# A windowed attention whose loop body handles one sequence instead of two, with values from a copy of the shifted tokens

**Profile.** How to read it: one execution, slowest core, us unless ns; L and a number is a source line. 1 busy time by engine, 2 the same in 40 slices (tenths; PEclk the granted TensorE clock), 3 DMA queues, 4 the chain that set the end, 5 groups by cost and what they waited for, 6 DMA issues and landing times.

```text
span 3895.4 us, 154438 instructions
## 1 busy us (share of the span) xinstructions
PE 3662.7 (94%) x61895; PEld 2380.8 (61%) x61911; DVE 2985.2 (77%) x5780; ACT 2416.5 (62%) x5284; POOL 2591.7 (67%) x2645
## 2 busy tenths in 40 slices
PE   8999989999999999999999999999999999999899
PEld 5665756666556666566666466666566665566664
DVE  6886768878678788687878688787787886777785
ACT  7885766666556666466666366665466664566673
POOL 4552347878558788377778287786487784677782
PEclk9999999999999999999999999999999999999999
DMA  2000000000000000000000000000000000000000
GB/s 76 0 0 1 0 1 3 3 8 3 23 3 3 3 8 3 24 3 3 8 3 3 23 3 3 9 3 3 23 3 3 8 3 24 2 3 8 3 3 23
DMA packets 12263, 32.63 MB, mean 8 GB/s; under 512 B 2397, under 2 KB 6665, under 8 KB 10897
## 3 DMA queue, kind: packets, MB, share of 16 engines
q1 hardware_dynamic: 11664, 23.36, 1.7%
HBM read 21.26 MB, written 2.10 MB: 6 GB/s over the span
## 4 chain that ended last, share of the span: by engine, by line
PE 78%; issue 4%; POOL 2%; ACT 1%; DVE 1%; POOLq 0%; ACTq 0%; DVEq 0%
PE banks L1372 19%; PE banks L1433 18%; PE banks L1415 9%; PE banks L1379 9%; PE banks L1452 7%; PE banks L1352 6%; PE banks L1391 4%; PE banks L1361 3%; POOL w_t L1239 1%; PE banks L1473 1%; PE banks L1340 1%; PE banks L1294 0%; PE banks L1332 0%; POOL w_t L1246 0%; DVE w_t L1570 0%
## 5 line engine op out<-in xcount | busy, mean ns | idle before, releaser
L1570 DVE TENSOR_TENSOR w_t<-banks,w_tab 128x512 f32<-128x512 f32 x1536 | 973.5, 675 | 119.1 <-ACT w_sq L1744 116.8
L1239 POOL TENSOR_TENSOR w_t<-w_t 128x512 f32<-128x512 f32 x768 | 982.6, 1280 | 101.6 <-DVE w_t L1570 101.6
L1372 PE MATMUL banks<-w_qk,w_xs 128*128 128x512 f32 x1512 | 854.8, 649 | 129.7 <-issue 122.0
L1744 ACT ACTIVATE w_sq<-banks 128x512 f32<-128x512 f32 x768 | 459.0, 598 | 722.3 <-PE banks L1372 697.9
L1433 PE MATMUL banks<-w_vo,w_xs 128*32 128x256 f32 x12288 | 819.0, 381 | 0.0
L1433 PEld LDWEIGHTS banks<-w_vo,w_xs 128*32 128x32 f32 x12288 | 448.7, 111 | 184.9 <-issue 6.5
L1379 PEld LDWEIGHTS banks<-ident,w_t 128*128 128x128 f32 x3072 | 386.6, 146 | 244.6 <-issue 243.4
L1574 DVE TENSOR_REDUCE w_ss<-w_sq 128x16 f32<-128x1024 f32 x384 | 468.4, 1220 | 82.1 <-ACT w_sq L1744 56.7
L1379 PE MATMUL banks<-ident,w_t 128*128 128x128 f32 x3072 | 478.5, 280 | 14.3 <-POOL w_t L1246 12.5
L1255 POOL TENSOR_TENSOR w_pr<-w_fold,w_keep 128x512 f32<-128x512 f32 x384 | 453.6, 1181 | 0.5
L1778 ACT ACTIVATE w_us<-banks 128x512 f32<-128x512 f32 x768 | 415.1, 585 | 48.0 <-PE banks L1433 47.7
(11 more groups left out here) (215 smaller groups left out, 5587.4 us busy)
## 6 DMA issues: line engine op xcount, KB each, us to landing
w_qk<-w_qk_in SPq DMA_DIRECT2D x6, 1024.0 KB, 4.8
w_v<-w_v_in SPq DMA_DIRECT2D x6, 512.0 KB, 5.8
w_o<-w_o_in SPq DMA_DIRECT2D x6, 512.0 KB, 6.4
m_w<-m_w_in SPq DMA_DIRECT2D x6, 342.0 KB
xT<-x_in SPq DMA_DIRECT2D x4, 512.0 KB, 5.9
out<-kept SPq DMA_DIRECT2D x8, 256.0 KB, 2.0
m_w<-m_w_in SPq DMA_DIRECT2D x6, 171.0 KB
r_tab<-r_tab_in SPq DMA_DIRECT2D x1, 512.0 KB
```

What stands on the lines that cost most here:

```text
L1239: nc.gpsimd.tensor_tensor(half, half, t2[b][:, i * C:(i + 1) * C], ALU.add).then_inc(S[added], 1)
L1372: nc.tensor.matmul(banks[:, i, :], x[:], wqk[:, i * INNER + hh * C:i * INNER + (hh + 1) * C], start=True, stop=True).then_inc(S["qk"], 1)
L1570: nc.vector.tensor_tensor(turned, source, table.unsqueeze(1).broadcast_to([P, HALF, 2, WD // 2]), ALU.mult).then_inc(S[name], 1)
L1744: nc.scalar.activation(sq[:, i].rearrange("p h d -> p (h d)"), banks[:, i, :], ACT.Square)\
```

**Old kernel.**

| what | value |
|---|---|
| PE (TensorE matmul) busy | 3662.7 us, 94% of the span |
| DVE, POOL, ACT busy | 2985.2, 2591.7, 2416.5 us |
| chain that ended last | PE 78%, issue 4%, POOL 2% |
| PE idle before the projection L1372, ended by "issue" | 122.0 us, 38 times |
| ACT copy into `xs`, L1739 | 384 times, mean 304 ns |
| DVE guard, L1577 | 384 times, mean 591 ns |
| instruction queue of the DMA | 533 packets, 8.73 MB |

**Reference program.**

```python
x = shift_tokens(x)            # the upper 64 features come from the token before
q, k, v = split(x @ Wqkv)      # 16 heads of 64
q = l2norm(q) * q_scale        # t / maximum(norm(t), 1e-12)
k = l2norm(k) * k_scale
q, k = rotary(q), rotary(k)    # with a scale for each position
# windows of 32 tokens; a query sees itself and the 32 tokens before it
attn = softmax(mask(8 * q @ k.T))
x = x + (attn @ v).reshape(b, n, 1024) @ Wo
```

**Change tried.** The loop body becomes one sequence (four steps) and runs 13 trips; behind it four steps are written out instead of eight. The ring `xs` shrinks to two tiles. ScalarE copies each tile of `xs` into a second pair of tiles, `xv`, once in two steps, and the value matmuls read that copy. The guard ahead of the logarithm becomes a maximum with a tensor that holds 1e-24 everywhere. The rest of the diff drops the index `k` of the sequence in the pair.

```diff
-    xs = [sb(f"w_xs{t}", [P, P]) for t in range(2 * TILES)]
+    xs = [sb(f"w_xs{t}", [P, P]) for t in range(TILES)]
+    xv = [sb(f"w_xv{t}", [P, P]) for t in range(TILES)]
+    floor = sb("w_floor", [P, 2 * HALF])
...
-        for i in range(begun, RING):
-            one(i % STEPS, i // STEPS, i // STEPS, lambda lag: lag <= i)
-        with eng.Fori(1, B // 2 - 1) as pair:
-            for k in range(2):
-                for j in range(STEPS):
-                    one(j, k, pair * 2 + k, lambda lag: True)
-        for k in range(2):
+        for i in range(begun, 2 * STEPS):
+            one(i % STEPS, i // STEPS, lambda lag: lag <= i)
+        with eng.Fori(2, B - 1) as seq:
             for j in range(STEPS):
-                one(j, k, B - 2 + k, lambda lag: True, k == 1)
+                one(j, seq, lambda lag: True)
+        for j in range(STEPS):
+            one(j, B - 1, lambda lag: True, True)
...
+                            pe.wait_ge(S["kept"], passed(tiles(layer, j, seq, 2)))
...
-                        x, half = xs[at(j, k, 3, RING) // 2], (j - 3) % 2
+                        x, half = xv[at(j, 3, STEPS) // 2], (j - 3) % 2
...
-                nc.vector.tensor_scalar(ss[b][:], ss[b][:], 1e-24, None, ALU.max).then_inc(S["guarded"], 1)
+                nc.vector.tensor_tensor(ss[b][:], ss[b][:], floor[:], ALU.max).then_inc(S["guarded"], 1)
...
-                        if live(6):
-                            act.wait_ge(S["u_made"], passed(n(6) * 2))
-                        elif live(1) and not live(2):
+                        if live(1) and not live(2):
                             act.wait_ge(M["residual"], finished(layer, 0))
                         if j == 1:
-                            shift(xs[2 * k + 1], 1, seq)
+                            shift(xs[1], 1, seq)
                         else:
-                            shift(xs[2 * (1 - k)], 0, seq + 1)
+                            shift(xs[0], 0, seq + 1)
+                    if live(2) and j % 2 == 0:
+                        act.wait_ge(S["shifted"], passed(tiles(layer, j, seq, 0) * 2))
+                        if live(5):
+                            act.wait_ge(S["u_made"], passed(n(5) * 2))
+                        nc.scalar.activation(xv[at(j, 2, STEPS) // 2][:], xs[at(j, 2, STEPS) // 2][:], ACT.Copy)\
+                            .then_inc(S["kept"], 1)
```

More of the change, by code:

```diff
@@ L62 @@
 r_ssq r_logged r_inv r_evicted r_ratio r_gated r_wo r_added r_cleared
-w_shifted w_fused w_fused_taken0 w_fused_taken1 w_qk w_q_squared w_k_squared w_k_rotated w_q_rotated w_sums w_guarded
+w_shifted w_kept w_fused w_fused_taken0 w_fused_taken1 w_qk w_q_squared w_k_squared w_k_rotated w_q_rotated w_sums w_guarded
 w_logged w_rnorm w_k_added w_q_added w_k_normed w_q_spun w_k_spun w_q_ready w_k_ready w_u_made w_u_taken w_scored w_folded w_maxed
@@ L1083, in layers @@
     N = B * STEPS
-    RING = 2 * STEPS
     DRAIN = 5
@@ L1119, in layers @@
     S = {n: sem("w_" + n) for n in (
-        "weights mlp_weights shifted fused fused_taken0 fused_taken1 qk q_squared k_squared k_rotated q_rotated sums "
+        "weights mlp_weights shifted kept fused fused_taken0 fused_taken1 qk q_squared k_squared k_rotated q_rotated sums "
         "guarded logged rnorm k_added q_added k_normed q_spun k_spun q_ready k_ready u_made u_taken scored folded maxed "
@@ L1136, in pipeline, with one, at @@
     def pipeline(eng, layer, iteration, begun):
-        def one(j, k, seq, live, final=False):
-            iteration(j, k, seq, lambda lag: layer * N + seq * STEPS + (j - lag + 1), live, final)
-        for i in range(begun, RING):
-            one(i % STEPS, i // STEPS, i // STEPS, lambda lag: lag <= i)
-        with eng.Fori(1, B // 2 - 1) as pair:
-            for k in range(2):
-                for j in range(STEPS):
-                    one(j, k, pair * 2 + k, lambda lag: True)
-        for k in range(2):
+        def one(j, seq, live, final=False):
+            iteration(j, seq, lambda lag: layer * N + seq * STEPS + (j - lag + 1), live, final)
+        for i in range(begun, 2 * STEPS):
+            one(i % STEPS, i // STEPS, lambda lag: lag <= i)
+        with eng.Fori(2, B - 1) as seq:
             for j in range(STEPS):
-                one(j, k, B - 2 + k, lambda lag: True, k == 1)
+                one(j, seq, lambda lag: True)
+        for j in range(STEPS):
+            one(j, B - 1, lambda lag: True, True)
         for j in range(DRAIN):
-            one(j, 0, B, lambda lag: lag > j)
-    def at(j, k, lag, size):
-        return (STEPS * k + j - lag) % size
+            one(j, B, lambda lag: lag > j)
+    def at(j, lag, size):
+        return (j - lag) % size
     def finished(layer, c):
@@ L1211, in _ @@
             nc.gpsimd.memset(power[:], -0.5).then_inc(S["ready"], 1)
-            pool.wait_ge(S["ready"], passed(3))
+            nc.gpsimd.memset(floor[:], 1e-24).then_inc(S["ready"], 1)
+            pool.wait_ge(S["ready"], passed(4))
             pool.sem_inc(sem("gate"), 1)
@@ L1231, in invert, with iteration @@
                     nc.gpsimd.tensor_tensor(inverse[:], spread[:], power[:], ALU.pow).then_inc(M["inverse"], 1)
-                def iteration(j, k, seq, n, live, final):
+                def iteration(j, seq, n, live, final):
                     def add(i, lag, rotated, added):
-                        b = at(j, k, lag, 2)
+                        b = at(j, lag, 2)
                         pool.wait_ge(S[rotated], passed(n(lag) * 2))
@@ L1241, in iteration @@
                     if live(1):
-                        b = at(j, k, 1, 2)
+                        b = at(j, 1, 2)
                         pool.wait_ge(S["rnorm"], passed(n(1)))
@@ L1245, in iteration @@
                         keys = t1[b][:, C:2 * C].rearrange("p (h d) -> p h d", d=WD)
-                        nc.gpsimd.tensor_tensor(keys, keys, rn[at(j, k, 1, 4)][:, HALF:2 * HALF].unsqueeze(2)
+                        nc.gpsimd.tensor_tensor(keys, keys, rn[at(j, 1, 4)][:, HALF:2 * HALF].unsqueeze(2)
                                                 .broadcast_to([P, HALF, WD]), ALU.mult).then_inc(S["k_normed"], 1)
@@ L1249, in iteration @@
                     if live(3):
-                        f = fold[at(j, k, 3, 4)][:]
+                        f = fold[at(j, 3, 4)][:]
                         seen = bass.AP(tensor=f.tensor, offset=f.offset, ap=[list(f.ap[0]), [1, 2], [FOLD, HALF], [1, WIN]])
@@ L1254, in iteration @@
                             pool.wait_ge(S["p_turned"], passed(n(5)))
-                        nc.gpsimd.tensor_tensor(pr[at(j, k, 3, 2)][:], seen,
+                        nc.gpsimd.tensor_tensor(pr[at(j, 3, 2)][:], seen,
                                                 keep[:].unsqueeze(2).broadcast_to([P, 2, HALF, WIN]), ALU.mult)\
@@ L1258, in iteration @@
                     if live(2):
-                        f = fold[at(j, k, 2, 4)][:]
+                        f = fold[at(j, 2, 4)][:]
                         pool.wait_ge(S["centred"], passed(n(2)))
-                        levels = rn[at(j, k, 2, 4)][:, 0:HALF].rearrange("p (g b) -> p b g", b=2)
+                        levels = rn[at(j, 2, 4)][:, 0:HALF].rearrange("p (g b) -> p b g", b=2)
                         heads = f.rearrange("p (b g) c -> p b g c", b=2)
@@ L1268, in iteration @@
                         pool.wait_ge(S["inverse"], passed(n(2)))
-                        nc.gpsimd.tensor_tensor(f, f, tot[at(j, k, 2, 4)][:].unsqueeze(2)
+                        nc.gpsimd.tensor_tensor(f, f, tot[at(j, 2, 4)][:].unsqueeze(2)
                                                 .broadcast_to([P, HALF, FOLD]), ALU.mult).then_inc(S["weighted"], 1)
@@ L1364, in down, with iteration @@
                         last.then_inc(M["down"], 1)
-                def iteration(j, k, seq, n, live, final):
+                def iteration(j, seq, n, live, final):
                     t, hh = j // 2, j % 2
-                    x = xs[2 * k + t]
+                    x = xs[t % TILES]
                     tail = not live(0)
@@ L1375, in spin @@
                     def spin(i, name):
-                        source = t1[at(j, k, 1, 2)]
+                        source = t1[at(j, 1, 2)]
                         for g in range(NPAIR):
@@ L1386, in turn_probabilities @@
                         pe.sem_inc(sem("gate"), 1)
-                        p = pr[at(j, k, 4, 2)][:].rearrange("p s (a g) r -> p s a (g r)", a=2)
+                        p = pr[at(j, 4, 2)][:].rearrange("p s (a g) r -> p s a (g r)", a=2)
                         for par in range(2):
@@ L1395, in apply_probabilities @@
                         tv, hv = ((j - 4) % STEPS) // 2, j % 2
-                        own, before = us[at(j, k, 4, 4)], us[at(j, k, 6, 4)]
+                        own, before = us[at(j, 4, 4)], us[at(j, 6, 4)]
                         pe.wait_ge(S["p_taken"], passed(n(4)))
@@ L1445, in scores @@
                         tk, hk = ((j - 1) % STEPS) // 2, (j - 1) % 2
```

(29 more changed lines are left out.)

**Effect.** Run time went down by 4.2%.

The changed kernel took 3731.7 us (3730.6 to 3733.2) against 3896.06 us before, each the median of four executions: a ratio of 0.9579 with a 95% interval of 0.9567 to 0.9591, 164 us less. The forecast was 3727 us.

What follows compares the result with a forecast made beforehand. The prediction took the kernel in the local attention to be bound by TensorE, with no wait for data. From 3897 us it took 177 for the old jumps and added 7 for the new: 3727 us, range 3705 to 3770.

Steps and rivals of the forecast that it cites:

- First term: Local attention loop: 30 old jumps back on TensorE cost 5.9 us each, 177 us to be saved.
- Second term: Local attention loop: 72 new jumps on TensorE, at a tenth of a microsecond each, give back about 7 us.

**Why the forecast held, and where its terms were off.**

- **Main cause: the loop body of TensorE became small enough to stay in its instruction buffer.** The forecast said so, and that step was right. With eight steps in the body (1148 matmuls) TensorE fetched its instructions anew in every trip and stood idle 122.0 us before the first projection of a trip; with four steps (574 matmuls) the idle time is 31.6 us and the instruction queue carries 137 packets instead of 533. In the first layer's loop code arrives in the first trip alone, and none in the five trips behind it. With the loop of eight steps put back alone, the kernel took 3897.64 us, 1.0009 times the kernel before, again with 122.9 us idle and 536 packets. With the loop written out on TensorE alone it fetched 472 packets and did not wait before the projection: the time is lost at a jump to code that is gone, and not by fetching in straight order.
- **Size, not the number of sequences or of jumps.** With one sequence in the body and its score matmuls issued three times (1086 matmuls), the idle time rose to 352.5 us at 74 places and the packets to 1025. Issued twice (830 matmuls), the body stayed in five layers of six. Each of the two was run once. The forecast took its evidence from the first attention, whose loop of 500 matmuls ran five trips at 0 GB/s, and 574 did fall on that side.
- **What the wait brings along.** After idle times of 3.5 to 5.0 us TensorE ran for some microseconds at a granted clock of 0.50, 1.2 instead of 2.4 GHz. Behind 27 of the 30 old jumps the first two projections took 2.04 or 2.05 us instead of 1.10; behind the other three they took 1.10 us, and the matmuls after them were slow. The busy time of TensorE fell from 3662.7 to 3592.4 us although the work is the same.
- **First term mis-sized: what the old jumps cost.** The forecast was 30 jumps at 5.9 us, 177 us, read from four trips of the first layer. With TensorE's loop written out, so that it never jumps, the kernel took 0.9488 of the time before: 200 us less, 6.6 us for each old jump. The timeline of the kernel before shows one reason: the first layer, on which the forecast rests, has the shortest trips of all six. Its idle times are 3.5 to 3.9 us; those of the last layer are mostly longer:

```profile
3442.69 2.05 PE L1372 MATMUL banks<-w_qk,w_xs 128*128 128x512 f32 x2 [3.55 <-issue]
...
3505.05 2.04 PE L1372 MATMUL banks<-w_qk,w_xs 128*128 128x512 f32 x2 [5.04 <-issue]
...
3689.94 2.04 PE L1372 MATMUL banks<-w_qk,w_xs 128*128 128x512 f32 x2 [4.98 <-issue]
```

  Four trips there take 247.3 us, 61.8 each, and 61.1 to 61.3 each in the four layers between, against 60.6 in the first layer. Another reason is the time of eight steps without a jump: the forecast took 54.7 us from steps within the loop, and written out they take 54.4 us in the first layer. Over all 30 jumps the idle time is 4.0 us on average, and the 70.3 us of busy time that went with the half clock are another 2.3 us for each.
- **Second term mis-sized: what the new jumps cost.** The forecast gave 72 jumps a tenth of a microsecond each, 7 us. A trip takes 27.68 us in the loop and 27.19 us written out, so a jump that finds its code costs 0.49 us, 35 us in all.
- The two errors nearly cancel: 200 - 35 = 165 us, where the forecast had 177 - 7 = 170, and 164 was measured. That the forecast came within 5 us is therefore in part luck: with the first term alone put right it would have been 3704 us, with the second alone 3755.
- **Copy and guard lie off the path,** as the forecast had it: with the loop put back and both kept, the ratio was 1.0009 with an interval of 0.9999 to 1.0018. The copy takes 302 ns at the median, and no wait of TensorE ends with it. The guard as a maximum of two tensors takes 639 ns at the median where the one with a constant took 634.
- The Trainium skill, Runtime: NRT & Kernel Launch, section Instruction fetch mechanics, states a buffer of 2048 instructions for TensorE and 512 for most other engines, refilled in blocks of 16 KiB. On TensorE the runs agree: counted with a weight load for each matmul, the body of 830 matmuls has 1660 instructions and stays mostly, the body of 1086 has 2172 and does not; the 137 packets with 2.24 MB are of 16 KiB each. No run here shows the figure for the other engines. The same section warns that a jump out of the current two-page window waits for a fetch. The changed body, 574 matmuls with as many weight loads, is longer than two blocks of 256 instructions, and no code was fetched at its jumps, so for TensorE the measurement decides for the larger buffer.

**What to carry to other kernels.**

Where an engine that sets the time is idle at the first instruction of a loop body, and the profile calls the end of the wait "issue", look at the instruction queue of the DMA: if bytes arrive in every trip, the body does not stay in the buffer. Either halve the body until the queue falls silent, or, where the program's size allows it, write the loop out on that engine: here that took another 35 us off, since straight code was fetched in time. Keep a distance from the limit: the body of 830 matmuls stayed in five layers and not in the sixth.

**What was not expected of the hardware.**

- A jump back that finds its code still costs TensorE 0.49 us. The idle time behind such jumps is 0.39 to 0.51 us.
- Fetching keeps up with this kernel's steps (no such wait in the written-out loop at 472 packets), but not with a longer row of short matmuls. With the scores issued twice, 128 in a row, TensorE waited 37 times there, 43.2 us in sum; issued three times, 192 in a row, 286 times, 452.7 us in sum. Both happen in straight code too, ahead of the loop's first jump.
- At the edge of the buffer jumps can alternate: they waited 5.14, 0.41, 5.24, 0.41 us in the sixth layer when the body had 830 matmuls. The cause of the alternation stays open.
